# Moving the first feed-forward tile's entry into the last attention step

## The diff under test

VectorE normalises the first two tiles at the end of the last attention step, before the variance of the seventh tile. TensorE transposes tile 0 between `output` of the seventh tile and the last `turned` of that step, into bank 7, which the attention's finish uses in turn (`take`). ScalarE copies the transposes between the last two exponentials. Gate's products of tile 0 come between the last two units' `weigh`. The gate's products now go to PSUM banks 0 and 1 instead of 1 and 2, and the transposes of the later tiles to bank 2 instead of bank 0.

```diff
@@ ScalarE @@
+            def turn_x3(j, c):
+                bank = 7 if isinstance(j, int) and j < 1 else 2
+                act.activation(x3T[c % 2], ps[:, bank, 0:D].rearrange("p (k n) -> p k n", k=KD), ACT.Copy,
+                               saturate=False).then_inc(x3_read, 1)
...
                 exps(j, 3, 1)
+                if last == 1:
+                    act.wait_ge(x3_full, 1)
+                    turn_x3(0, 0)
                 exps(j, 3, 0)
...
-                act.activation(gl[c % 2], ps[:, 1:3, :].rearrange("p a (h t) -> p (a h) t", t=P),
+                act.activation(gl[c % 2], ps[:, 0:2, :].rearrange("p a (h t) -> p (a h) t", t=P),
                                ACT.Gelu_apprx_tanh).then_inc(g_read, 1)
...
-            act.wait_ge(x3_full, 1)
-            turn_x3(0, 0)
             feed(0, 0)
@@ VectorE @@
                 if not first:
                     residual(j - 1)
+                if last == 1:
+                    dve.wait_ge(f_rs, 1)
+                    for n in range(2):
+                        normalise3(n, n)
...
-            dve.wait_ge(f_rs, 1)
-            for j in range(2):
-                normalise3(j, j)
             divide(NT - 1)
@@ TensorE @@
+            def turn_x3(j, c):
+                first = isinstance(j, int) and j < 1
+                if first:
+                    take(x3_read, 1)
+                else:
+                    pe.wait_ge(x3_read, j)
+                pe.wait_ge(x3n_ok, j + 1)
+                for k in range(KD):
+                    last = pe.transpose(ps[:, 7 if first else 2, k * P:(k + 1) * P], x3n[c % 2][:, k * P:(k + 1) * P],
+                                        identf[:])
+                last.then_inc(x3_full, 1)
...
+            def first_gate():
+                pe.wait_ge(f8_ok, 2)
+                pe.wait_ge(s_read, 16 * NT)
+                pe.wait_ge(x3_read, 1)
+                expand(0, 0, 0).then_inc(g_full, 1)
...
                 if not first:
                     output(j - 1)
+                if last == 1:
+                    turn_x3(0, 0)
                 turned(i, c, 3, 0, last > 1)
...
             step(2, 3, 1)
+            first_gate()
             weigh(2, 3, 3, 0)
             weigh(2, 3, 3, 1)
...
-            turn_x3(0, 0)
+            turn_x3(1, 1)
             divide(NT - 1)
-            turn_x3(1, 1)
-            pe.wait_ge(x3_read, 1)
-            expand(0, 0, 1).then_inc(g_full, 1)
             back(NT - 1)
             expand(0, 1, 3).then_inc(up_full, 1)
             output(NT - 1)
```

More of the change, by code:

```diff
@@ L790, in _ @@
             weighted(NT - 1)
-            def turn_x3(j, c):
-                act.activation(x3T[c % 2], ps[:, 0, 0:D].rearrange("p (k n) -> p k n", k=KD), ACT.Copy,
-                               saturate=False).then_inc(x3_read, 1)
             def feed(i, c, last=False):
@@ L1179, in variances, with token, normalise3 @@
                 dve.tensor_scalar(fve[:, a:b], fmv[:, a:b, 1], EPS, None, ALU.add).then_inc(f_ve, 1)
+            def token(j):
+                return R[:, bass.ds(j, 1), :].rearrange("p a d -> p (a d)")
+            def normalise3(j, c):
+                if not (isinstance(j, int) and j < 2):
+                    dve.wait_ge(x3_full, j - 1)
+                dve.tensor_scalar(x3n[c % 2], token(j), fmv[:, bass.ds(j, 1), 0], frs[:, bass.ds(j, 1)], ALU.subtract,
+                                  ALU.mult).then_inc(x3n_ok, 1)
             def step(i, c, last=9):
@@ L1223, in _ @@
             variances(*FSPAN[1])
[L1225 to L1232, removed]
             def add(j):
@@ L1559, in output, with expand @@
                 pe.matmul(ps[:, 7, 0:D], attw[:, WO], attT, start=True, stop=True).then_inc(wo_full, 1)
+            def turn_x3(j, c):
[9 more added lines that the diff above has]
+                last.then_inc(x3_full, 1)
+            def expand(c, side, bank):
+                for t in range(NHID):
+                    for k in range(KD):
+                        last = pe.matmul(ps[:, bank + t // 4, (t % 4) * P:(t % 4 + 1) * P],
+                                         w8g[:, side, k, t * P:(t + 1) * P], x3T[c % 2][:, k], start=k == 0,
+                                         stop=k == KD - 1)
+                return last
+            def first_gate():
[3 more added lines that the diff above has]
+                expand(0, 0, 0).then_inc(g_full, 1)
             pe.wait_ge(consts, 1)
@@ L1713, in _ @@
             step(2, 3, 1)
+            first_gate()
             weigh(2, 3, 3, 0)
             weigh(2, 3, 3, 1)
-            pe.wait_ge(f8_ok, 2)
-            pe.wait_ge(s_read, 16 * NT)
             pe.wait_ge(e_ok, 8 * NT)
[L1722 to L1736, removed]
             def output3(j, c):
@@ L1756, in feed @@
                 pe.wait_ge(x3_read, j + 1)
-                expand(c, 0, 1).then_inc(g_full, 1)
+                expand(c, 0, 0).then_inc(g_full, 1)
                 expand(c, 1, 3 + 3 * (c % 2)).then_inc(up_full, 1)
```

## What the kernel has to compute

```python
x = x + ssm(layernorm(x))
x = x + cross_attention(layernorm(x), ctx)      # softmax(q k / sqrt(8)) v, then Wo
h = layernorm(x).astype(E4M3)
gate, up = h @ w_gating[0], h @ w_gating[1]     # 256 -> 1024
x = x + (gelu(gate) * up).astype(E4M3) @ w_linear
```

## Baseline

| what | value |
|---|---|
| median of 3 runs | 286.79 us (285.73 to 286.81) |
| the profiled execution | 286.72 us, span 284.8 us |
| TensorE products / VectorE / ScalarE / GpSimd busy | 223.1 / 230.0 / 194.0 / 103.9 us |
| 242.9 to 251.2 us (last attention step): TensorE, VectorE, ScalarE busy | 7.70, 3.52, 7.95 of 8.30 us |
| 251.2 to 259.5 us (from the last step's end to the last residual): TensorE, VectorE, ScalarE busy | 6.48, 4.78, 5.01 of 8.30 us |
| 259.5 to 277.2 us (feed-forward): TensorE busy | 17.70 of 17.70 us |
| two transposes of a feed-forward tile, in the chain that ended last | 0.22 us |

### Profiler output for the unedited kernel

The page is one execution under the profiler, slowest core; times in us unless marked ns, Lnnn a source line. Parts: engine busy times, 40 slices in busy tenths (PEclk is TensorE's granted clock), DMA queues, the critical chain, the costliest instruction groups (busy, mean ns, idle before and its releaser), DMA issues.

```text
span 284.8 us, 5685 instructions
## 1 busy us (share of the span) xinstructions
PE 223.1 (78%) x2053; PEld 120.3 (42%) x2058; DVE 230.0 (81%) x454; ACT 194.0 (68%) x276; POOL 103.9 (36%) x149
## 2 busy tenths in 40 slices
PE   0097437977585794685979999999999999998994
PEld 0053224442453643532442434343434343347993
DVE  3949995998699999999897698979797988636663
ACT  2539233468889889683466788878797878874552
POOL 6980993000014003655445172636454910100000
PEclk9999859999989898567595799999999999999999
DMA  6960000008302200010100101010101010000111
GB/s 210 400 230 1 0 0 2 0 1 321 121 3 55 96 2 0 10 46 0 30 24 22 36 10 49 16 48 17 42 23 43 26 37 3 1 2 2 37 55 58
DMA packets 12466, 14.80 MB, mean 52 GB/s; under 512 B 2248, under 2 KB 10520, under 8 KB 12440
## 3 DMA queue, kind: packets, MB, share of 16 engines
q1 hardware_dynamic: 12440, 14.46, 15.8%
HBM read 10.17 MB, written 1.05 MB: 39 GB/s over the span
## 4 chain that ended last, share of the span: by engine, by line
PE 43%; DVE 42%; ACT 6%; issue 4%; DMA 2%; SPq 1%; POOL 0%; DVEq 0%; ACTq 0%
DVE mx L1050 12%; PE ps L1521 8%; PE ps L1733 5%; PE ps L1503 4%; PE ps L1472 4%; DVE pp L986 3%; DVE xc L917 3%; PE ps L1320 3%; DVE hh L989 3%; PE ps L1408 2%; PE ps L1744 2%; PE ps L1449 2%; DVE am L1011 2%; DVE bb L973 1%; PE ps L1300 1%
## 5 line engine op out<-in xcount | busy, mean ns | idle before, releaser
L1050 DVE TENSOR_REDUCE mx<-ps 128x2 f16<-128x512 f32 x128 | 81.8, 686 | 15.4 <-PE ps L1472 14.6
L1472 PE MATMUL ps<-xpp 31*128 31x256 f16 x256 | 44.4, 291 | 6.3 <-DVE mx L1050 5.0
L453 POOL TENSOR_TENSOR taps<-taps,ropet 128x512 f32<-128x512 f32 x16 | 20.6, 1286 | 55.7 <-ACT taps L631 46.7
L744 ACT ACTIVATE xc<-ps 128x1024 f32<-128x1024 f32 x32 | 30.6, 1003 | 6.0 <-PE ps L1503 6.0
L1320 PE MATMUL ps<-W,xq 128*128 128x512 bf16 x91 | 24.7, 417 | 5.6 <-ACT xq L555 1.9
L1503 PE MATMUL ps<-xpp 32*128 32x256 f16 x256 | 27.4, 284 | 1.2 <-ACT xc L744 0.9
L1521 PE MATMUL ps<-xc,dtt 128*32 128x256 f32 x256 | 22.8, 421 | 0.0
L1472 PEld LDWEIGHTS ps<-xpp 31*128 31x128 f16 x256 | 12.8, 94 | 22.4 <-DVE mx L1050 21.0
L744 ACT ACTIVATE al<-ps 128x1024 f32<-128x1024 f32 x16 | 16.4, 1025 | 6.2 <-PE ps L1503 6.2
L744 ACT ACTIVATE pp<-ps 128x1024 f32<-128x1024 f32 x16 | 16.4, 1024 | 4.9 <-PE ps L1503 4.9
L1503 PEld LDWEIGHTS ps<-xpp 32*128 32x128 f16 x256 | 8.4, 93 | 22.4 <-issue 8.7
(11 more groups left out here) (173 smaller groups left out, 560.0 us busy)
## 6 DMA issues: line engine op xcount, KB each, us to landing
xpp<-xpp SPq DMA_DIRECT2D x96, 32.0 KB, 1.9
W<-w_x SPq DMA_DIRECT2D x1, 2048.0 KB, 12.1
W<-w_gate SPq DMA_DIRECT2D x1, 2048.0 KB, 7.5
X<-x_in SPq DMA_DIRECT2D x2, 512.0 KB, 4.5
W<-w_dt SPq DMA_DIRECT2D x1, 1024.0 KB, 7.5
W<-w_lin SPq DMA_DIRECT2D x1, 1024.0 KB, 10.0
X<-ctx_in SPq DMA_DIRECT2D x1, 1024.0 KB, 5.8
out<-R SPq DMA_DIRECT2D x8, 128.0 KB, 1.7
```

Of the source, the lines that this page charges most:

```text
L453: pool.tensor_tensor(tqk[:, n], tqk[:, n], ropet[:], ALU.mult).then_inc(qk_add[n], 1)
L744: act.activation(pt[2 * u + q], ps[:, p:p + 2, :], ACT.Exp).then_inc(e_ok, 1)
L1050: dve.tensor_reduce(mx[b][:, hg, :, 2 * pair + e], ps[:, e, :].rearrange("p (q k) -> p q k", q=2), AX, ALU.max, negate=True).then_inc(s_re ...
L1472: yield pe.matmul(ps[:, g % 2, q * D:(q + 1) * D], qst[slot][head, b, hg, q * P:(q + 1) * P], kst[slot][head, b, hg, :], start=True, stop= ...
```

## Timing with the edit

New time over old: 1.0089, so slower.

| | before | after |
|---|---|---|
| median of 10 runs | 286.97 us | 289.45 us |
| ratio, 95% interval | | 1.0089 (1.0063 to 1.0116) |
| the profiled execution | 286.72 us, span 284.8 us | 290.05 us, span 288.1 us |

The ratio is 2.55 us (0.0089 x 286.97), between 1.8 and 3.3 us. It lies on the forecast side, but the time is past the upper end of the range, 289.1 us.

What follows compares the result with a forecast made beforehand. The last attention tile's dependent path sets the end up to 259.5 us, then TensorE's feed-forward pace. The copy of the sums 1.8 us late, less 0.26 us given back, nets about 1.6 us: 288.4 us, range 287.5 to 289.1.

Steps and rivals of the forecast that it cites:

- the direction and the path: Last attention tile into feed-forward: TensorE's program order delays the last weighted sums; slower by over 0.5%, chance 0.61.
- The last exponential: End of the last attention step: the moved exponential should end near 254.0 us and not set the path.
- the delay of the last weighted sums: Last attention step: waiting transposes and gate's products (0.89 us) start them near 254.7 instead of 252.70 us, 2.0 us late.
- The copy of the sums: Behind the last weighted sums: it moves from 253.96 to about 255.8 us, 1.8 us late.
- what is given back: Between the last division and its back transposes: gate's products filled a wait, and removing them gives back 0.26 us.
- that the change leaves the feed-forward alone: Feed-forward behind the last attention tile: it runs at TensorE's pace, 2.88 us per tile, untouched by the change.
- The strongest way to the other side: Last attention step: gate's products land in the old exponential wait, without the full shift; 286.4 us; over 0.5% faster, 0.06.

## Looking back

### Why the prediction was right in direction and too small

The forecast was 288.4 us, with a range up to 289.1; the kernel took 289.45 us, against 286.97 before.

**The main cause, shown.** TensorE works through its list in order. The move put two pieces into places that looked idle and were not. The first tile's transposes stood ahead of the last score products and had to wait for the seventh tile's residual and then for a normalisation: TensorE sat 0.99 us in front of them. Gate's products stood ahead of the last weighted sums, which could have run after 0.19 us, and took 1.00 us. From the seventh tile's residual to the third tile's transposes the trace had 8.15 us before and 10.14 after, 1.99 of the 2.41 us that it shows in all. With the normalisation made early and the transposes sent to a free bank, so that nothing was waited for, this stretch fell to 8.96 us; with gate's products put back behind the division alone it was 9.45 us; with both edits 8.27 us. So the wait cost 1.18 us and gate's place 0.69 us, each by as much with the other as without, and 0.12 us is the rest. The Trainium skill (PSUM — Partial Sum Buffer, Engine vs sequencer instructions) says that TensorE's products start and complete in program order; the trace agrees, with the score products starting at 253.52 us right behind the transposes that had waited until 253.18.

**Right: the direction and the path.** The forecast named this chain (it counted tiles from zero and called the seventh tile's residual the sixth): residual, normalisation, transposes, score products, weighted sums, gate's products, last weighted sums, copy. The chain of the kernel after runs through just these. The last exponential was rightly left off it: it was forecast to end about 2.7 us after the residual's start and ended after 2.75 us (253.95 + 1.02 - 252.22).

**Too small: the delay of the last weighted sums.** They were to start 2.0 us later, counted from the residual, and started 2.22 us later (255.84 - 252.22 = 3.62 us against 252.70 - 251.30 = 1.40). The score products began 1.30 us after the residual's start instead of 1.15, and gate's products added 1.00 us to the chain instead of 0.89. The copy of the sums came 2.10 us later instead of 1.8.

**Too large: what is given back.** Taking gate's products out from behind the division was to return the 0.26 us between the division's end (256.18) and the transposes of the way back (256.44). After the change 0.15 us of them stay (259.20 to 259.35). From the division's transposes to the third tile's transposes the trace had 4.75 us before (254.70 to 259.45) and 4.64 after (257.72 to 262.36): 0.11 us. Hardly any of it comes from gate's products. From the division's transposes to those of the way back it was 1.74 us before, 1.63 after the change, and 1.64 with gate's products put back there: they had been filling a wait that stayed, and about 0.10 us is the second tile's transposes, which no longer stand there. Net 1.99 us (2.10 - 0.11) instead of 1.6.

**Wrong: that the change leaves the feed-forward alone.** The forecast took the feed-forward, 2.88 us per tile, as untouched. (That is the step of some tiles; the 17.77 us from the third tile's transposes to the start of the last tile's products are six steps, 2.96 us each.) The change had exchanged the order of two waits of TensorE ahead of each later tile's transposes, and this passed as part of moving a function, whose old lines the diff leaves out. From the third tile's transposes to the start of the last tile's products it took 18.19 us instead of 17.77. With the two waits put back in their old order, banks and places as changed, it was 17.77 us again and the entry unchanged. One wait is for the normalised tile, the other, which ended last, for ScalarE's copy of the tile before. Put first, it was followed by one more instruction of TensorE's list, and from the copy's end to the transposes' weight load the fifth tile took 0.23 us instead of 0.12. This 0.42 us was no term of the sum at all, and with the undersized entry it took the time past the range: 1.99 + 0.42 = 2.41 us in the trace, and 2.55 us measured.

**The strongest way to the other side** supposed that gate's products would land in the old wait for the exponential. There was such a wait, but it was too short. The last unit's weighted sums started 1.19 us behind the third unit's before the change (251.51 to 252.70), and again 1.19 us behind them with gate's products put back alone (253.91 to 255.10). Of this the third unit's sums take 1.00 us on the chain, which leaves 0.19 us for products that take 1.00. Even with the wait for the normalisation taken out, gate's products kept the last weighted sums back: the stretch from the seventh residual to the third tile's transposes took 8.96 us with them there and 8.27 with them behind the division.

**Left open.** The single costs are read from one profile of each kernel; the times do not separate them, as with gate's products put back alone the kernel took 289.24 us against 289.45. Why the seventh tile's residual itself started at different times, 251.30 us before and 252.22 after, no run settles.

### What to carry to other kernels

Before work is moved into an idle slot of an engine that works in order, ask two things: are its inputs ready when the engine gets there, and is it over before the next entry of the list could run? Here the moved products were 1.00 us long in a wait of 0.19, and the wait in front of the moved transposes cost more than they did, 1.18 us against 0.69. And when a function is moved, compare the order of its waits line by line: in a stage bound by that engine, putting the wait that ends last ahead of the other one cost about 0.1 us for each of four tiles.

### What the runs showed of the hardware that was not expected

- The order of two waits costs time when one of them ends just before the work behind it. In the saturated feed-forward the transposes' weight load came 0.12, 0.05, 0.12 and 0.11 us behind the end of ScalarE's copy in four tiles when the wait for that copy stood second, and 0.23, 0.12, 0.23 and 0.22 us when it stood first; over the stage this was 0.42 us.
- The seventh tile's residual began between 250.36 and 252.30 us in the profiles of the five changed kernels, though TensorE's instructions are the same ahead of it. The mean granted TensorE clock between 120 and 145 us was 0.71 in the earliest of them and 0.66 in the others; in the kernel before it was 0.69, with the residual at 251.30. The profiled spans alone would have made the change look 0.9 us worse than the two stretches show. Stretches counted from a common event, at a granted clock of 1.00, agreed to 0.01 us wherever the instructions in them were the same.
